# A transformer block over 168 token ids on one core: a new order of the beginning, and the projections' products spread four to a slot

### What is the reference?

```python
probs = softmax(table, axis=1)          # 168 x 512
h = probs[x]                            # 4 x 1024 x 512
z = layernorm(h)
q, k, v = z @ Wq.T, z @ Wk.T, z @ Wv.T  # 16 heads of 32
scores = q @ k.T / sqrt(32), causal     # softmax over earlier positions
h = h + (softmax(scores) @ v) @ Wp.T
w_t = clip(round(weight / mean|weight|), -1, 1) * mean|weight|
out = h + layernorm(h) @ w_t.T + bias
```

### Which lines change?

- The loop's passes: Wp's 12 products stand in three slots of four (before: four, then eight), the ternary weight's 8 in two slots of four (before: one of eight). The output comes three slots later. Three PSUM banks `tl` in turn hold a tile's projections (before two), and `ring` has three banks (before four).
- The beginning on TensorE: the counts run between the quads, right behind each quad's scores; the values of quads 0 and 1 come before the last quad's scores, in the `tl` banks of the counts. `place_values` waits for each pair of value copies instead of for `amax`.
- VectorE and ScalarE copy the last quad's scores in the loop's slot 0; the maximum over Wp is taken in two halves between quads, and that over the values in slot 1 (before slot 2), from SBUF.
- GpSimd runs the all-reduce of the maxima ahead of the gathers of quad 3 (before: behind them).
- `attend` of tile 0 waits for the part of `v_blk` that it reads, not for all of it.

```diff
-    H_AT = {OL_AT + 1: range(0, 4), OL_AT + 2: range(4, 12)}
-    N_AT = OL_AT + 3
+    H_AT = {OL_AT + 1: range(0, 4), OL_AT + 3: range(4, 8), OL_AT + 4: range(8, 12)}
+    N_AT = OL_AT + 5
...
-    Y_AT = {XL_AT + 2: range(0, 8)}
+    Y_AT = {XL_AT + 2: range(0, 4), XL_AT + 3: range(4, 8)}
...
-    OUT_AT = XL_AT + 3
+    OUT_AT = XL_AT + 4
-    NROW, NRING, NWT = 3, 4, 4
+    NROW, NRING, NWT, NTL = 3, 3, 4, 3
...
+        score_banks = ring + [tl[2]]
... GpSimd
             for q in range(QUADS):
+                if q == QUADS - 1:
+                    pool.wait_ge(s_amax, 4)
+                    nc.gpsimd.partition_all_reduce(gmax..., amax..., P, ABSMAX).then_inc(s_gmax, 1)
                 pool.wait_ge(s_quad[q], 16)
                 for t in range(QUAD_TILES):
                     fetch_quad(t, q)
-            pool.wait_ge(s_amax, 3)
-            nc.gpsimd.partition_all_reduce(gmax..., amax..., P, ABSMAX).then_inc(s_gmax, 1)
... ScalarE
             keep_k(0)
-            for g in range(QUADS):
-                if g + 1 < QUADS:
-                    keep_k(g + 1)
-                keep_scores(g)
-                for e in range(6 + 2 * g, 8 + 2 * g if g + 1 < QUADS else 2 * TPB):
-                    take_log(e)
-                if g + 1 < QUADS:
-                    sum_wf(g)
+            keep_k(1)
+            keep_scores(0)
+            for e in (6, 7, 8):
+                take_log(e)
+            keep_k(2)
+            keep_scores(1)
+            for e in (9, 10, 11):
+                take_log(e)
+            keep_k(3)
+            keep_scores(2)
+            for e in (12, 13, 14, 15):
+                take_log(e)
...
-                if n < 2:
-                    keep_v(n)
-                if n == 2:
-                    sum_wf(KC - 1)
+                if n == 0:
+                    keep_scores(3)
+                    keep_v(0)
+                if n == 1:
+                    keep_v(1)
+                if 0 <= n - WF_AT < KC:
+                    sum_wf(n - WF_AT)
... VectorE
             keep_q(0)
+            one_hot(6)
+            one_hot(7)
             fix(0, 0, 2, 3)
-            for g in range(QUADS):
-                keep_scores(g)
-                if g + 1 < QUADS:
-                    keep_q(g + 1)
+            keep_scores(0)
+            keep_q(1)
+            reach_of_wp(0)
+            keep_scores(1)
+            keep_q(2)
+            reach_of_wp(1)
+            keep_scores(2)
+            keep_q(3)
...
                 if n == 0:
-                    reach_of_wp()
-                if n == 2:
+                    keep_scores(3)
+                if n == 1:
                     reach_of_v()
                     scale_up()
-                if n == 3:
-                    make_v_blocks()
+                    make_ones()
+                    make_v_blocks(0)
+                if n in (2, 3):
+                    make_v_blocks(n - 1)
+                if n == 4:
                     normalize_probs()
... TensorE
-            for g in range(QUADS):
-                if g + 1 < QUADS:
-                    keys(g + 1)
-                score_quad(g)
-                if g + 1 < QUADS:
-                    queries(g + 1)
-                for e in range(6 + 2 * g, 8 + 2 * g if g + 1 < QUADS else 2 * TPB):
-                    count(e)
-            pe.wait_ge(s_wv, 16)
...
-            for g in range(QUADS):
-                by_head(wv, g, av[g // 2][:, (g % 2) * T:(g % 2) * T + T], s_v_ps if g % 2 else None)
-            def place_values():
-                pe.wait_ge(s_vt, 4)
-                pe.wait_ge(s_amax, 3)
-                pe.wait_ge(s_ln, 2 * TPB)
+            keys(1)
+            score_quad(0)
+            for e in (6, 7, 8):
+                count(e)
+            queries(1)
+            keys(2)
+            score_quad(1)
+            for e in (9, 10, 11):
+                count(e)
+            queries(2)
+            keys(3)
+            score_quad(2)
+            for e in (12, 13, 14, 15):
+                count(e)
+            queries(3)
+            values(0)
+            score_quad(3)
+            values(1)
...
-                    if m == 0:
-                        pe.wait_ge(s_vblk, 11)
+                    if t == 0:
+                        pe.wait_ge(s_vblk, 3 * (u // 2) + 5)
...
-                    wait(pe, s_out, t - 1)
+                    wait(pe, s_out, t + 1 - NTL)
```

More of the change, by code:

```diff
@@ L76, in lm_tower_kernel @@
     STEPS = UB
-    NROW, NRING, NWT = 3, 4, 4
+    NROW, NRING, NWT, NTL = 3, 3, 4, 3
     FIX_AT = {6: 1, 20: 2, 32: 3, 44: 4, 56: 5, 68: 6, 80: 7}
-    HI_AT, WP_AT, TERN_AT = 7, 9, 16
+    WF_AT, HI_AT, WP_AT, TERN_AT = 3, 7, 9, 17
     QUAD_TILES = 2
@@ L176, in lm_tower_kernel @@
         av = [pb("av0"), pb("av1")]
-        tl = [pb("tl0"), pb("tl1")]
+        tl = [pb(f"tl{i}") for i in range(NTL)]
+        score_banks = ring + [tl[2]]
         s_ids, s_tbl, s_bias = sem("ids_in"), sem("tbl_in"), sem("bias_in")
@@ L296, in _ @@
             for q in range(QUADS):
+                if q == QUADS - 1:
+                    pool.wait_ge(s_amax, 4)
+                    nc.gpsimd.partition_all_reduce(gmax[:].rearrange("p a b -> p (a b)"),
+                                                   amax[:].rearrange("p a b -> p (a b)"), P, ABSMAX).then_inc(s_gmax, 1)
                 pool.wait_ge(s_quad[q], 16)
@@ L299, in _ @@
                     fetch_quad(t, q)
-            pool.wait_ge(s_amax, 3)
-            nc.gpsimd.partition_all_reduce(gmax[:].rearrange("p a b -> p (a b)"), amax[:].rearrange("p a b -> p (a b)"),
-                                           P, ABSMAX).then_inc(s_gmax, 1)
             pool.wait_ge(s_sdram, 16)
@@ L358, in keep_scores @@
                     nc.scalar.copy(by_id[:, :, HQ * g + a, :],
-                                   ring[a][0:TH, 0:2 * T].rearrange("p (c t) -> p c t", c=2)).then_inc(s_s_act, 1)
+                                   score_banks[a][0:TH, 0:2 * T].rearrange("p (c t) -> p c t", c=2)).then_inc(s_s_act, 1)
             def sum_wf(c):
@@ L366, in _ @@
             keep_k(0)
-            for g in range(QUADS):
-                if g + 1 < QUADS:
-                    keep_k(g + 1)
-                keep_scores(g)
-                for e in range(6 + 2 * g, 8 + 2 * g if g + 1 < QUADS else 2 * TPB):
-                    take_log(e)
-                if g + 1 < QUADS:
-                    sum_wf(g)
+            keep_k(1)
[10 more added lines that the diff above has]
+                take_log(e)
             def keep_v(r):
                 act.wait_ge(s_v_ps, r + 1)
-                pair = av[r][:, 0:2 * T].rearrange("p (g t) -> p g t", g=2)
+                pair = tl[r][:, 0:2 * T].rearrange("p (g t) -> p g t", g=2)
                 nc.scalar.copy(v_t[:, 2 * r:2 * r + 2, 0:T], pair).then_inc(s_vt, 1)
@@ L408, in _ @@
                     wait(act, s_h, t - 1)
-                    nc.scalar.copy(o_hi[:, t % 2], tl[t % 2][:].rearrange("p (c i) -> p c i", c=KC)).then_inc(s_ohi, 1)
+                    nc.scalar.copy(o_hi[:, t % 2], tl[t % NTL][:].rearrange("p (c i) -> p c i", c=KC)).then_inc(s_ohi, 1)
                 if (t := tile_at(n, XT_AT)) is not None:
@@ L412, in _ @@
                     wait(act, s_y, t - 1)
-                    nc.scalar.copy(x_hi[:, t % 2], tl[t % 2][:].rearrange("p (c i) -> p c i", c=KC)).then_inc(s_xhi, 1)
+                    nc.scalar.copy(x_hi[:, t % 2], tl[t % NTL][:].rearrange("p (c i) -> p c i", c=KC)).then_inc(s_xhi, 1)
         @block.vector
@@ L454, in _ @@
             nc.vector.tensor_copy(lnt_t[:, 2:4, :], av[1][:, 0:2 * T].rearrange("p (c t) -> p c t", t=T)).then_inc(s_lntt_d, 1)
-            for c in range(3, TPB):
+            for c in range(3, 6):
                 one_hot(c)
@@ L471, in keep_scores @@
                     nc.vector.tensor_copy(by_id[:, :, HQ * g + a, :],
-                                          ring[a][0:TH, 0:2 * T].rearrange("p (c t) -> p c t", c=2)).then_inc(s_s_dve, 1)
+                                          score_banks[a][0:TH, 0:2 * T].rearrange("p (c t) -> p c t", c=2)).then_inc(s_s_dve, 1)
             fixed = {"ops": 0}
@@ L484, in fix, with reach_of_wp @@
                 nc.vector.tensor_tensor(log, log, line, ALU.min).then_inc(s_lcount, 1)
+            def reach_of_wp(half):
+                dve.wait_ge(s_wp, 16)
+                nc.vector.tensor_reduce(amax[:, 0, half:half + 1], wp[:, 2 * half:2 * half + 2, :].rearrange("p c n -> p (c n)"),
+                                        AX.X, ALU.max, apply_absolute_value=True).then_inc(s_amax, 1)
             keep_q(0)
+            one_hot(6)
+            one_hot(7)
             fix(0, 0, 2, 3)
-            for g in range(QUADS):
-                keep_scores(g)
-                if g + 1 < QUADS:
-                    keep_q(g + 1)
+            keep_scores(0)
[6 more added lines that the diff above has]
+            keep_q(3)
             dve.wait_ge(s_ident, 5)
```

(90 more changed lines are left out.)

### What does the profiler show before the change?

The page is one execution under the profiler, slowest core; times in us unless marked ns, Lnnn a source line. Parts: engine busy times, 40 slices in busy tenths (PEclk is TensorE's granted clock), DMA queues, the critical chain, the costliest instruction groups (busy, mean ns, idle before and its releaser), DMA issues.

```text
span 457.4 us, 10068 instructions
## 1 busy us (share of the span) xinstructions
PE 425.7 (93%) x3223; PEld 361.4 (79%) x3223; DVE 370.7 (81%) x1525; ACT 321.1 (70%) x820; POOL 135.5 (30%) x157
## 2 busy tenths in 40 slices
PE   2981999889999999999999999999999999999984
PEld 1871989768888888888888888888888888888851
DVE  5661486798999999999988888888888888888753
ACT  5482177558877777787877777777777777777720
POOL 3051120232233333333333333333333333332211
PEclk9996575979999999999999999999999999999999
DMA  7787341345444444444444444444444454441101
GB/s 268 286 285 233 122 135 69 115 145 166 165 158 160 153 160 160 160 153 162 155 162 166 164 165 160 166 167 168 168 168 167 168 168 168 168 168 48 45 25 46
DMA packets 16285, 71.28 MB, mean 156 GB/s; under 512 B 1842, under 2 KB 1874, under 8 KB 12226
## 3 DMA queue, kind: packets, MB, share of 16 engines
q0 software_dynamic: 7520, 52.43, 33.5%
q1 hardware_dynamic: 8714, 18.21, 11.4%
HBM read 58.29 MB, written 12.35 MB: 154 GB/s over the span
## 4 chain that ended last, share of the span: by engine, by line
issue 55%; POOL 25%; PE 14%; DVE 2%; ACT 2%; DMA 1%; POOLq 0%; SPq 0%; DVEq 0%
POOL wq L321 9%; POOL wq L286 6%; POOL rows L281 6%; POOL rstd L325 4%; PE av L694 3%; PE av L791 3%; PE tl L816 2%; PE av L750 2%; PE ring L768 2%; DMA tbl<-table 1%; ACT rows L394 1%; PE tl L670 1%; PE ring L718 0%; PE tl L750 0%; PE tl L672 0%
## 5 line engine op out<-in xcount | busy, mean ns | idle before, releaser
L791 PEld LDWEIGHTS av<-v_blk,WT 128*128 128x128 f32 x1408 | 205.0, 198 | 17.1 <-ACT WT L387 1.3
L394 ACT ACTIVATE rows<-rows,nb 128x168 f32<-128x168 f32 x512 | 188.3, 432 | 20.6 <-DVE nb L577 20.3
L791 PE MATMUL av<-v_blk,WT 128*128 128x66 f32 (+1 forms) x1408 | 201.9, 265 | 0.5 <-ACT WT L387 0.4
L816 PE MATMUL tl<-packed,parts 128*128 128x512 f16 x640 | 185.4, 383 | 3.9 <-DVE parts L612 2.5
L577 DVE CUSTOM_DVE_ANT_0 rows<-rows,lcount,neg_one 128x168 f32<-128x168 f32 x512 | 174.2, 387 | 10.2 <-DMA rows<-quad_rows,ids_col 10.2
L387 ACT COPY WT<-ring 128x512 f32<-128x512 f32 x192 | 102.5, 534 | 81.0 <-PE ring L768 78.4
L768 PE MATMUL ring<-ident,rows 128*128 128x128 f32 x672 | 109.0, 281 | 0.6 <-ACT rows L394 0.6
L768 PEld LDWEIGHTS ring<-ident,rows 128*128 128x128 f32 x672 | 85.7, 149 | 14.9 <-ACT rows L394 1.0
L816 PEld LDWEIGHTS tl<-packed,parts 128*128 128x128 f16 x640 | 73.1, 126 | 30.6 <-DVE parts L612 2.8
L321 POOL TENSOR_TENSOR wq<-wv,bias_b 128x512 f32<-128x512 f32 x32 | 43.0, 1344 | 155.8 <-DVE wv L622 146.3
L281 POOL DMA_INDIRECT rows<-score_rows,ids_col x30 | 30.5, 1017 | 105.5 <-PE ring L768 105.0
(11 more groups left out here) (109 smaller groups left out, 238.6 us busy)
## 6 DMA issues: line engine op xcount, KB each, us to landing
out<-wv SPq DMA_DIRECT2D x32, 256.0 KB, 2.0
quad_rows<-by_id SPq DMA_DIRECT2D x4, 441.0 KB
score_rows<-by_id SPq DMA_DIRECT2D x1, 1764.0 KB
wk<-wk_t SPq DMA_DIRECT2D x1, 1024.0 KB, 6.8
wq<-wq_t SPq DMA_DIRECT2D x1, 1024.0 KB, 9.1
wv<-wv_t SPq DMA_DIRECT2D x1, 1024.0 KB, 11.3
wp<-wp_t SPq DMA_DIRECT2D x1, 1024.0 KB, 13.4
wf<-wf_t SPq DMA_DIRECT2D x1, 1024.0 KB, 14.9
```

Of the source, the lines that this page charges most:

```text
L394: ex = nc.scalar.activation(w, w, ACT.Exp, bias=nb[:, n % 4, a:a + 1], scale=-1.0)
L791: mm = nc.tensor.matmul(av[b][:, at:at + V1 * (1 + two)], WT[:, m % NWT, step, :], v_blk[:, k // UB, k % UB, :, :].rearrange("p s d -> p ( ...
L816: mm = nc.tensor.matmul(tl[s][:], a[:, s, c, :], b[:, c, :], start=(i == 0), stop=(i == len(passes) - 1))
```

### How long did it take before?

| | |
|---|---|
| time, median of 3 (lowest to highest) | 463.1 us (462.22 to 463.23) |
| the profiled execution: own time, span | 459.18 us, 457.4 us |
| busy share of the span: PE, DVE, ACT, POOL | 93%, 81%, 70%, 30% |
| PE busy and granted clock, 23 to 34 us | 9.85 of 11 us, 1.00 |
| PE busy and granted clock, 34 to 46 us | 2.59 of 12 us, 0.64 |
| PE busy and granted clock, 46 to 57 us | 11.00 of 11 us, 0.50 |
| PE busy and granted clock, 69 to 80 us | 11.00 of 11 us, 0.50 |
| PE busy and granted clock, 115 to 430 us | all of it, 1.00 |
| first `attend` product / last one | 56.16 us / 437.34 us |
| DMA, 23 to 34 us | 287 GB/s, 0.90 of the engines' time |

### What was expected?

The prediction took TensorE to set the pace in the steady part. From 463.1 us it took 12 for the loop and 9 for the beginning and added 1 for the tail: 443 us, range 434 to 453.

### Faster or slower?

The kernel now needs 5.2% more time.

| | before | after |
|---|---|---|
| time, median | 462.98 us | 488.39 us (483.82 to 492.32) |
| ratio, 95% interval | | 1.052 [1.045, 1.059] |
| the profiled execution: own time, span | 459.18, 457.4 us | 488.66, 486.9 us |
| first / last attention product starts | 56.16 / 437.34 us | 48.53 / 464.55 us |
| from the last attention product to the end of the span | 20.1 us | 22.4 us |

The kernel became 5% slower. The ratio compares the means of the runs without the changed kernel's slowest, 492.32 us, which counts as a slow run. The span says where the time went: the beginning gave 7.6 us, the tail took 2.3 us, and the stretch between the first and the last attention product grew from 381.2 to 416.0 us, by 34.8.

A forecast was written before the change was run, and what follows sets the result against it.

The forecast's parts named there:

- Attention products beside float16 passes are cheaper, 0.5 us per tile: Steady loop on TensorE: twelve more float32 attention products beside passes, each about 0.045 us cheaper, give about 0.5 us per tile.
- the 12 us counted for it: Steady loop: the saving counted as 0.4 us per tile for VectorE's little slack, times some 30 tiles.
- VectorE's 10.46 us of work per tile fits under 11.2 us: Steady loop: VectorE's work, 89.40% of 11.70 us, still fits under 11.2 us per tile, with little slack.
- The strongest way to the other side: Beginning and loop: late quad 3 gather, TensorE at half clock, VectorE holding 11.7 us per tile; about 465 us; slower 0.04.
- The beginning, 9 us sooner: Beginning: quad 2 stored earlier, placing no longer waits for the maximum; first attention product about 9 us sooner than 56.16.
- The wait for quad 2's gather: Beginning: VectorE's 10.22 us wait before the change; quad 2 would be stored before the whole score table enters the queues.
- quad 3's scores came 6.9 us later (6 were forecast): Beginning, counted against the gain: quad 3's scores come some 6 us later.
- quad 3's gather, feared behind the big store: Beginning: quad 3's gather meets the big store; in the slower case it lands as late as quad 2's did.
- The tail, 1 us lost: End of the kernel: tile 30's later products fall beside tile 31's chain, costing 1 us.

### Why was the prediction wrong?

The main cause of the measured outcome: the new slots put VectorE's statistics, normalization and output between two steps that stand in a loop over tiles, and made this loop 12.47 us long, longer than TensorE's work of about 11.25 us per tile and than the 11.70 us of the kernel before. The loop runs from a tile's first attention product through TensorE's order to the transposes of o, over ScalarE's cast to VectorE's low part of o, on through VectorE's order to the division that empties the attention's bank, and to the next tile's first product. With the statistics alone moved out of that stretch the period fell by 1.01 us and the kernel took 450.7 us instead of 488.4; with the 0.67 us output step alone moved out it fell by 0.66 us, and the kernel took 467.2 us.

- **Attention products beside float16 passes are cheaper, 0.5 us per tile.** Right in mechanism and size, by the rows: TensorE's own work per tile went from 11.70 to about 11.25 us. But TensorE no longer set the pace, so the 12 us counted for it did not come.
- **VectorE's 10.46 us of work per tile fits under 11.2 us.** This is the step that failed. The sum, taken from the kernel before, says only that VectorE has the capacity. What counts is which of its steps stand, in its fixed order, between the result that it waits for and the result that another engine waits for. In the kernel before, VectorE's steps between these two results and their counterpart on TensorE made a loop of about 10.7 us, 1 us under the period, and TensorE never waited for that division; the change added 1.2 us on VectorE's side and 0.56 us on TensorE's. Nor did the sum stay as it was: in the changed kernel VectorE was busy for 11.26 us per tile (90.30% of 12.47), about 1.0 us of it because one maximum ran beside GpSimd's add. But busy time was not the limit: with that add reduced to 8 columns it fell to 10.26 us per tile, 28 us in all, and the period stayed at 12.47 us and the time at 486.5 us.
- **The strongest way to the other side** was a late gather, TensorE at half clock through the first tiles, and VectorE's fuller slots holding the loop at 11.7 us per tile: 465 us. The slots were near the right cause, but their size was not worked out. Following one tile's waits through both engines' new order could have shown it: the durations of the steps that fell into the stretch were in the trace of before. The half clock did come, a granted clock of 0.50 from 46 to 76 us, where the kernel before had 0.72 to 0.84 from 58 to 70; but the new beginning with the old slots had it from 46 to 70 us too, and was faster than the kernel before.
- **The beginning, 9 us sooner.** Nearly right: the first attention product came 7.6 us sooner, and with the old slots of the passes put back the new beginning alone, with its three PSUM banks for the projections, took 453.4 us, 10.2 us less than the kernel before. The wait for quad 2's gather went as said, quad 3's scores came 6.9 us later (6 were forecast), and quad 3's gather, feared behind the big store, cost VectorE 0.15 us (up to 1.8 us in the runs with one thing altered). What replaced it was not foreseen: 4.65 us of waiting for the all-reduce of the maxima.
- **The tail, 1 us lost.** It lost 2.3 us.

No run reached the forecast 443 us. The nearest, with the statistics moved, took 450.7 us, which lies within the range of the forecast: there the loop is 11.46 us long, still longer than TensorE's 11.25, and five tiles of the first half take about 1.3 us more for a pair of VectorE's steps on the log counts. The attention's products of a half of the heads have a single PSUM bank; whether a second one would open the loop was not tried.

### What carries over to other kernels?

Before moving a step by slots, write down for each engine the order of one period and follow the loop: from a result that another engine waits for, back through both engines' orders, to the same result one period earlier. The longest such loop bounds the period, even when every engine's busy sum is below it and when no wait shows in the trace of before. A step that nobody waits for belongs behind the one that somebody waits for, and the repair here was a change of order in two lines, not less work.

### What did the runs show of the hardware?

- A maximum on VectorE (two inputs in SBUF, 0.39 us) took 1.40 us when it fell beside GpSimd's 128x512 float32 add of 1.34 us, once in every steady tile; with the add cut to 8 columns it took 0.39 us. In the kernel before, the statistics (one input) ran beside that add and took 0.69 us, against 0.68 without it. The Trainium skill, in "SBUF — State Buffer", section "Who interferes with whom", says that a VectorE instruction with two SBUF inputs contends with a GpSimd instruction that reads SBUF, and that one with at most one, outside VectorE's two-port modes, does not; these rows agree. Here the lengthening lay ahead of a wait and cost nothing in the period.
- TensorE's granted clock fell to 0.50 in two tiles of the changed kernel's steady part, each time after waits of 1.0 and 1.2 us within one tile, and cost 3.1 us each; pairs of waits just as long, at 172 and 198 us, had no such fall. Why was not tried.
- The all-reduce of the maxima started 4.2 us after VectorE's last maximum had ended (38.77 to 42.99 us), where the same instruction before started 1.8 us after (44.91 to 46.69). In the four runs with one thing altered it started 3.4 to 4.1 us after. No run here tells why; it makes VectorE's longest wait in the new beginning.
